# Graph attention with residual and layer norm: the order of mask, normalisation, statistics, folds and code transposes within a step

## The diff under test

In each step three orders change. ScalarE masks the adjacency first and normalises the finished rows afterwards. VectorE does divisor, residual, neighbours' factors and the first statistics instruction before the low half of x, unpacks after the variance, and moves the fold behind the weights and the pack behind the low half of the values. TensorE turns the codes after the x transpose and the projection. No instruction is added or removed.

```diff
 TensorE
-                    if at.split and c % 2 == 0:
-                        code_pair(at.G * 2 + 2 + c // 2, c // 2, m)
-
                     if at.xpose or at.proj:
                         wait(pe, xT_ok, n + 1)
                     ...
                     if at.first_pair is not None:
                         code_pair(at.first_pair, at.first_pair, at.first_pair * 2)
+                    if at.split and c % 2 == 0:
+                        code_pair(at.G * 2 + 2 + c // 2, c // 2, m)
                     if at.main:
 ScalarE
-                    if at.main and at.after_first:
-                        normalise(at)
                     if at.mask:
                         ...
                             adj_q[:, slot], ACT.Sign, bias=consts[:, 5:6]).then_inc(mask_ok, 1)
+                    if at.main and at.after_first:
+                        normalise(at)
 VectorE
                     if rows.on:
                         rows.divisor()
-                    if at.fold:
-                        fold(at.G * 2 + (c + 5) // 2, (c + 5) // 2 % 2)
+                        rows.residual()
+                    if at.split:
+                        first = ...
+                        quad = neighbours(c, first)
+                    if rows.on:
+                        rows.moments()
                     if at.xpose:
                         x_low(1 - i, n + 1)
-                    if at.fold:
-                        pack(at.G * 2 + (c + 5) // 2, (c + 5) // 2 % 2)
                     if rows.on:
-                        rows.residual()
-                    if at.split:
-                        first = ...
-                        quad = neighbours(c, first)
-                        unpack(c, at.G * 2 + 2 + c // 2, m)
-                    if rows.on:
-                        rows.moments()
                         rows.variance()
                         rows.check()
                     if at.split:
+                        unpack(c, at.G * 2 + 2 + c // 2, m)
                         if c == 0:
                             wait(dve, s1_in[1 - gpar], ...)
                         weights(c, m, 1 - gpar, quad)
+                    if at.fold:
+                        fold(at.G * 2 + (c + 5) // 2, (c + 5) // 2 % 2)
                     if at.proj:
                         ...
                                                        op0=ALU.mult, op1=ALU.subtract).then_inc(lo_ok, 1)
+                    if at.fold:
+                        pack(at.G * 2 + (c + 5) // 2, (c + 5) // 2 % 2)
```

More of the change, by code:

```diff
@@ L802, in group @@
                         rows.divisor()
-                    if at.fold:
-                        fold(at.G * 2 + (c + 5) // 2, (c + 5) // 2 % 2)
-                    if at.xpose:
-                        x_low(1 - i, n + 1)
-                    if at.fold:
-                        pack(at.G * 2 + (c + 5) // 2, (c + 5) // 2 % 2)
-                    if rows.on:
                         rows.residual()
@@ L814, in group @@
                         quad = neighbours(c, first)
-                        unpack(c, at.G * 2 + 2 + c // 2, m)
                     if rows.on:
                         rows.moments()
+                    if at.xpose:
+                        x_low(1 - i, n + 1)
+                    if rows.on:
                         rows.variance()
```

## What the kernel has to compute

```python
Wh = einsum('bnd,od->bno', h, W)
s1 = Wh @ a1
s2 = Wh @ a2
e = leaky_relu(s1[:, :, None] + s2[:, None, :], negative_slope=0.2)
e = where(adj > 0, e, NEG_INF)
attention = softmax(e, axis=-1)
h_prime = einsum('bij,bjd->bid', attention, Wh)
x = layernorm(x + h_prime)
```

## Baseline

| what | value |
|---|---|
| time, median of 3 runs | 1027.42 us (1026.06 to 1028.72) |
| the profiled execution: its own time / its span | 1029.44 us / 1027.6 us |
| TensorE matmul busy | 884.7 us (86%) |
| VectorE busy | 783.6 us (76%), 128 steps |
| ScalarE busy | 520.4 us (51%) |
| GpSimd busy | 162.1 us (16%) |
| HBM traffic | 188 GB/s over the span, 194.48 MB in DMA packets |
| mean granted TensorE clock | 0.935 |
| ScalarE masks (L626): first and last start | 43.1 and 981.9 us, 124 of them, 2582 ns each |
| TensorE idle before the code transposes, until VectorE's unpack L765 | 105.6 us, 50 times |
| VectorE idle until the mask / until the x copy on ScalarE | 100.3 us, 59 times / 88.6 us, 55 times |

### Profiler output for the unedited kernel

One profiled execution on the slowest core, in us unless ns is written; L12 is line 12 of the kernel. 1 busy time (PEld: TensorE's weight loads), 2 busy tenths in 40 slices (PEclk: granted clock), 3 DMA queues, 4 the chain that ended last, 5 costly groups with the idle time before them and its releaser, 6 DMA issues.

```text
span 1027.6 us, 22454 instructions
## 1 busy us (share of the span) xinstructions
PE 884.7 (86%) x7316; PEld 748.6 (73%) x7316; DVE 783.6 (76%) x2014; ACT 520.4 (51%) x775; POOL 162.1 (16%) x582
## 2 busy tenths in 40 slices
PE   6598898798798888898888988889988889888997
PEld 4387787687687777687777777768777777777776
DVE  4877777777787777677777877777877777888882
ACT  5554455455555545554554554555455455454431
POOL 0001111111111111111111111111111111111111
PEclk9689998999999999899899999989998999999999
DMA  9898777877777878758777778776788687698411
GB/s 322 122 265 187 212 195 177 219 173 192 223 180 191 207 164 208 221 150 225 178 187 208 190 186 206 180 220 196 173 204 195 163 227 209 162 220 194 156 42 42
DMA packets 141032, 194.48 MB, mean 189 GB/s; under 512 B 21536, under 2 KB 71456, under 8 KB 140960
## 3 DMA queue, kind: packets, MB, share of 16 engines
q1 hardware_dynamic: 107168, 176.70, 67.2%
q10 hardware_dynamic: 33792, 16.85, 7.1%
HBM read 176.69 MB, written 16.84 MB: 188 GB/s over the span
## 4 chain that ended last, share of the span: by engine, by line
issue 55%; POOL 13%; ACT 12%; DVE 7%; PE 5%; POOLq 2%; ACTq 1%; DVEq 0%
ACT mask L626 10%; POOL rs L418 6%; POOL nm L420 2%; POOL nb L422 2%; POOL ve L415 2%; DVE ps_e L765 2%; POOLq L262 1%; PE acc L508 1%; PE acc L506 1%; PE acc L510 1%; DVE w L780 1%; DVE yb L708 1%; POOL words L407 1%; ACT xT L593 1%; DVE st L714 1%
## 5 line engine op out<-in xcount | busy, mean ns | idle before, releaser
L508 PE MATMUL acc<-v,w 128*128 128x257 f16 x2048 | 575.4, 281 | 0.0
L506 PE MATMUL acc<-v,w 128*128 128x257 f16 x2048 | 572.3, 279 | 0.0
L510 PE MATMUL acc<-v,w 128*128 128x257 f16 x2048 | 567.8, 277 | 0.0
L780 DVE SCALAR_TENSOR_TENSOR w<-s1r,cq,ps_e 128x512 f32<-128x512 f32 x512 | 348.0, 742 | 2.7
L626 ACT ACTIVATE mask<-adj_q,consts 128x2048 uint8<-128x2048 int32 x124 | 320.2, 2582 | 23.4 <-ACT yb L577 22.7
L577 ACT ACTIVATE yb<-yb,nb,rs 128x256 f32<-128x256 f32 x128 | 76.9, 601 | 444.7 <-POOL nb L422 444.7
L506 PEld LDWEIGHTS acc<-v,w 128*128 128x128 f16 x2048 | 203.9, 100 | 35.7
L510 PEld LDWEIGHTS acc<-v,w 128*128 128x128 f16 x2048 | 206.7, 101 | 31.2
L508 PEld LDWEIGHTS acc<-v,w 128*128 128x128 f16 x2048 | 204.2, 100 | 31.0
L455 PE MATMUL ps_c<-ident,code 128*128 128x128 f32 x128 | 31.7, 335 | 116.4 <-DVE ps_e L765 105.6
L415 POOL TENSOR_TENSOR ve<-mv,consts 128x1 f32<-128x1 f32 x128 | 24.5, 192 | 665.9 <-DVE mv L720 665.9
(11 more groups left out here) (63 smaller groups left out, 436.6 us busy)
## 6 DMA issues: line engine op xcount, KB each, us to landing
adj_q<-in_adj SPq DMA_DIRECT2D x128, 1024.0 KB, 6.8
xr<-in_x SPq DMA_DIRECT2D x34, 512.0 KB, 9.4
out_y<-yb ACTq DMA_DIRECT2D x32, 512.0 KB
xg<-in_x SPq DMA_DIRECT2D x31, 512.0 KB, 9.3
s1r<-s_rows SPq DMA_DIRECT2D x31, 256.0 KB, 8.2
s_rows<-words ACTq DMA_DIRECT2D x32, 2.0 KB
w_sb<-in_L_gnn_W SPq DMA_DIRECT2D x1, 256.0 KB, 2.7
a_sb<-in_L_gnn_a SPq DMA_DIRECT2D x1, 2.0 KB, 2.5
```

Source lines behind the costliest of these rows:

```text
L506: mm = pe.matmul(out, w_half[:, gpar, t, HIGH, c * P:(c + 1) * P], v[:, par, t, HI, 0:DV], start=(t == 0), stop=False)
L508: mm = pe.matmul(out, w_half[:, gpar, t, HIGH, c * P:(c + 1) * P], v[:, par, t, LO, 0:DV], start=False, stop=False)
L510: mm = pe.matmul(out, w_half[:, gpar, t, LOW, c * P:(c + 1) * P], v[:, par, t, HI, 0:DV], start=False, stop=(t == NT - 1))
L780: last = nc.vector.scalar_tensor_tensor(out=w[:, slot, c * TQ + j], in0=s1r[:, slot], scalar=cq[:, c % 2, j:j + 1], in1=edge_bytes[:, j * ...
```

## Expected

A ring through VectorE, GpSimd and ScalarE was taken to bound; without the mask in it, coupled engines take 6.5 us a step. Savings of 121 and 13 us from 1027 give about 893; predicted 892 us, between 868 and 935.

## Timing with the edit

Change in run time: -12.7%.

The kernel with the change took 896.73 us (median of 4 runs, 891.73 to 900.07) beside 1026.74 us for the kernel before: a ratio of 0.8727, 95% interval 0.8675 to 0.8779. It is 130 us faster. The profiled execution of the changed kernel took 891.73 us, with a span of 889.9 us.

The account below looks back on a forecast made before the run.

Parts of the forecast that it names:

- The ring as the bound: VectorE statistics, GpSimd, ScalarE normalisation, mask, x copy, back to VectorE: said to set 7.63 us a step.
- the mask's way out of it: On ScalarE, the mask ahead of the normalisation: 2.56 us leave the ring; residual and statistics stop waiting for the x copy.
- TensorE's wait at the codes: TensorE's code transposes waited 3.19 us for VectorE's unpack; said to hang on the ring through three engines.
- fewer gaps would keep TensorE at full clock: On TensorE: fewer gaps should also hold the full clock; no separate size was given.
- the shortened ring: After the mask moves, a ring of about 4 us is left, so the engines' own work bounds.
- 6.3 us a step for TensorE: TensorE's work: 5.32 us accumulation, 1.1 us transposes and projection at full clock, half a us less in odd steps.
- 6.5 us for the coupled engines: Step of TensorE (about 6.3 us) and VectorE (6.12 us) coupled by semaphores, taken as 6.5 us.
- The old pace: Step of the kernel before, taken as 7.63 us from the table.
- The sum: Whole kernel: 1027 minus 134, about 893 us, with the opening 45 us unchanged.
- the main part: About 110 steps with projection were to save 1.1 us each, 121 us.
- the last 18 steps: The last 18 steps were to save some 0.7 us each, 13 us.
- the strongest way to slowness: Late pack delays TensorE's code transpose: 3 us gap every second step plus 3 us slow clock, about 1040 us; slower 0.04.

## Review

### Why the prediction was right, and where its terms were off

The main cause is the order on ScalarE. Before, VectorE's statistics of a step, GpSimd's scale and bias, ScalarE's normalisation, its 2.6 us mask, its x copy, and VectorE's low half, residual and unpack up to the next statistics stood in a ring, some 7.8 us round (15.55 us in two steps), longer than the work of any engine in a step. Putting the mask ahead of the normalisation, alone, took the kernel from 1027.53 to 872.14 us. That it was a ring and not an engine's load was shown by length: one more power of 0.63 us a step on GpSimd, 16% busy, made the kernel before 71 us slower (its pair went from 15.55 to 16.80 us) and the changed one some 3 us, inside the noise (12.68 to 12.69 us a pair).

**The ring as the bound, and the mask's way out of it.** The prediction said that a ring and no engine sets the pace, and that TensorE's wait at the codes only hangs on it. Both were right. With the code transposes alone moved behind the projection the kernel took 1026.55 us, a ratio of 0.999; the wait went over in part to the x transpose. It also said that fewer gaps would keep TensorE at full clock: the mean granted clock rose from 0.935 to 0.977. That the shortened ring takes some 4 us is measured by no run; they show only that it no longer sets the pace.

By the Trainium skill, page "Perfetto Trace Analysis", section "Identifying the Most-Contended Engine", the most-contended engine is the one with the highest occupancy and is to be optimized first; for TensorE's headroom it looks at the use of its peak and the busy share of the weight loads, not at that of the matmuls. Before the change the busy shares were 76% for VectorE, 73% for TensorE's weight loads and 51% for ScalarE. No run here made one engine's work shorter, but the gain of 155 us came from reordering ScalarE, so in this case occupancy did not point at the path.

**The new pace.** The prediction took 6.3 us a step for TensorE: an accumulation of 5.32 us, 1.1 us of transposes and projection, and half a us less than that in odd steps; and 6.5 us for the coupled engines. With ScalarE's part alone an even step of TensorE took 6.43 us and an odd one 6.21, 6.32 on average. So 5.32 and 1.1 were right, and the odd step is only 0.22 us shorter; the terms as given come to 6.17 us and had been rounded up to 6.3. The changed kernel's median pair was 12.68 us, 6.34 a step, so the added 0.2 us for coupling was too much in the steady state: over 110 steps some 18 us in the kernel's favour. The old pace was taken too low as well: 7.63 us is an average that has the faster last steps in it, and the median pair of the first 112 steps was 15.55 us, 7.78 a step. So the steady gain was 1.4 us a step and not 1.1, 161 us over 112 steps.

**What took it back.** The sum had no term for places where the pace breaks. In the changed kernel the first 112 steps took 734.2 us (60.59 to 794.78), of which 56 pairs at the median of 12.68 make 710.1; 24.1 us are above it. In the kernel before 112 steps took 869.0 us against 870.8 for 56 pairs at its median. So 161 us of steady gain less 26 make 135 us gained in these steps, where the prediction had 121.

Some 15 of the 24 us lie at two turns of the program's outer loop, where a pair took 20.25 and 20.36 us. They were there before too (19.65 and 17.73 us beside 15.55), but the pairs right behind them were shorter (13.67 and 13.65 us).

Most of the other 9 us lie at every sixteenth step, and these were made by the change. VectorE's new order reads the neighbours' factors (cq, L771) right behind the residual. Every sixteenth step it needs factors that come from a projection of the same step, through ScalarE and GpSimd, and these are not ready. In the changed kernel:

```profile
252.27 0.83 PE L484 MATMUL ps_w<-wt_hl,xT 128*128 128x259 f16 x6
...
253.85 0.21 POOL L404 TENSOR_TENSOR words<-qc,down 128x8 f32 x1 [4.61 <-ACT qc L611]
...
254.62 0.17 DVE L771 TENSOR_SCALAR cq<-words 128x4 f32 x1 [1.68 <-POOL words L407]
...
260.25 0.48 DVE L750 SCALAR_TENSOR_TENSOR code<-mask,bits 128x256 int32<-128x256 int32 x1
...
260.86 0.43 PE L455 MATMUL ps_c<-ident,code 128*128 128x128 f32 x2 [1.55 <-DVE code L750]
```

VectorE stands 1.68 us, its whole step is later by that, the pack at its end too, and TensorE stands 1.55 us until the pack is done. VectorE has seven such waits, 10.8 us together, one in every sixteen steps. With ScalarE's part alone it has six, 2.7 us together, and the starts of every second projection of TensorE are 12.62 to 12.64 us apart, with no break but the opening and the two turns. With fold and pack alone put back ahead in the changed kernel, VectorE has the same wait, and TensorE does not feel it:

```profile
256.01 0.17 DVE L771 TENSOR_SCALAR cq<-words 128x4 f32 x1 [1.69 <-POOL words L407]
...
260.53 0.38 PE L455 MATMUL ps_c<-ident,code 128*128 128x128 f32 x2
```

So it takes both, the factors read early and the pack late. No run put the factors back alone.

**Luck in the number.** The spans of the two profiled executions differ by 137.7 us: 134.8 in the first 112 steps, 1.8 in the last 16, and 1.1 in the opening. The prediction had 121, 13 and nothing, 134 together. It was some 14 us too low in the main part and 11 too high in the last; these nearly cancel, and that 892 us came so near 896.73 is in part luck.

**The last steps.** The prediction had the last 18 steps save 0.7 us each, 13 us. From the 113th reciprocal to the end, 16 steps, the kernel before took 96.9 us and the changed one 95.1 us: 1.8 us. In proportion this was the worst term. With ScalarE's part alone the same stretch took 88.4 us. The cause is the strongest way to slowness that the prediction named, at another size: the pack, now the last instruction of VectorE's odd step, gates TensorE's code transpose, this gates the accumulation, and this the next step of VectorE. One round of this second ring at the end of the changed kernel, from the view of the chain that ended last (start us, us, what), between two reciprocals that are two steps apart:

```profile
819.02 0.18 DVE rd L699
...
822.09 2.06 DVE w L779 x3
824.14 0.67 DVE mask L742
824.84 0.50 DVE code L750
825.38 0.44 PE ps_c L455 x2
825.82 0.11 PE acc L505
...
831.04 0.12 PE acc L509
831.18 0.18 DVE rd L699
```

From 819.02 the chain stays on VectorE until the pack ends at 825.34, then goes to TensorE's codes and accumulation, and is back at VectorE at 831.18. The two engines take turns where they could overlap: 12.16 us, against the 10.86 us of the kernel with ScalarE's part alone. With fold and pack alone put back ahead in the changed kernel, the stretch took 88.0 us and the kernel 876.61 us.

In the main part the same ring is 12.68 us, as long as TensorE's 12.63, so it costs 0.05 us a pair and leaves nothing to catch up a stop with; with fold and pack back ahead the starts of TensorE's projections are 12.62 to 12.64 us a pair apart again (once 12.84) between the opening, the two turns and the last 16 steps. Of TensorE's 12 waits for the pack, 14.6 us in all, 2 are in the opening; 5, of 1.00 to 2.37 us, stand where VectorE had waited for the neighbours' factors (8.0 us together); 5, of 1.0 to 1.1 us, stand in the last 16 steps. With ScalarE's part alone there are none but the 2 in the opening. The prediction priced this wait at 3 us in every second step with the half clock behind it, some 148 us; it came in five even steps of the 56 in the main part and in five of the eight late ones, and behind the late ones the granted clock stayed at its higher level.

How the 25 us divide can be read from the traces. The profiled spans of the changed kernel and of the one with ScalarE's part alone are 19.6 us apart. Of this 6.7 lie in the last 16 steps, 2.8 in the steadily longer pair (0.05 x 56), 8.0 in TensorE's five waits behind VectorE's waits for the factors, and some 2.5 at the two turns of the loop; these come to 20.0. The first three hang on the late pack: with it back ahead they are gone. That kernel still took 6.8 us more in its first 112 steps than the one with ScalarE's part alone; some 4 of them lie in one pair of the opening, where TensorE waited 3.21 us for x data from a DMA (0.68 us in the other). Why that wait differs between the two is open.

**What VectorE's part bought.** It also shortens the first ring: alone it gave 939.76 us, through the residual and unpack that no longer stand in it. But as the mask's move already makes the ring short enough, nothing was left for it to gain. The gains of two cures for one ring didn't add here; their costs did. With VectorE's part alone TensorE's x transpose and projection, 0.89 us, stand in the pack's ring, between the codes and the accumulation, and the pair took 13.57 us against 12.68 us in the changed kernel. So moving the codes behind them, worth nothing alone, seems to be what pays once the pack is late; this is read from the timelines, and no run adds that move alone to VectorE's part.

### What to carry to other kernels

When each engine has idle time in a steady pace, look for a ring: follow one result through the engines until it meets itself a step later, and add up the pieces. Take the longest piece that does not belong to the ring's data out of the engine's list between two that do (here a mask between a normalisation and a copy). Then ask of each instruction that was pushed to the end of a step who waits for it in the next: a producer at the end of a list and its consumer ahead of the next engine's main work make two engines take turns. Ask of each instruction that was pulled forward whether its input is ready in every step: here it was not in one of sixteen. And try the parts of a change alone: here one of three gave 155 us, and all three 130.

### What the runs showed of the hardware that was not expected

At two places of the loop TensorE and VectorE both stop, with no releaser in the profile. In the changed kernel (timelines of TensorE and VectorE):

```profile
577.97 0.43 PE L447 MATMUL ps_x<-ident,xg 128*128 128x128 f32 x2 [3.88 <-issue]
```

```profile
575.93 0.48 DVE L750 SCALAR_TENSOR_TENSOR code<-mask,bits 128x256 int32<-128x256 int32 x1
582.37 0.17 DVE L699 RECIPROCAL rd<-acc 128x1 f32<-128x1 f32 x1 [5.96 <-issue]
```

TensorE stands 3.88 us here and 4.91 us at 366.59; with ScalarE's part alone it was 3.93 us (at 572.05) and 5.00 us (363.89), in the kernel before 4.32 us (676.82) and 5.10 us (427.87): the same steps and a like size in the three. In the other kernels such stops of TensorE lie between 2.93 and 5.18 us, and in two of them only one is marked. Behind the stop the granted clock falls. The pair of steps takes 7.6 us longer than its neighbours: beside the stop and the slow stretch VectorE's 1.68 us wait for the neighbours' factors is in it. The busy time of each engine in 4 us stretches of the changed kernel; the column behind POOL is the granted clock:

```profile
574.00:578.00 4.00, 0.12 (x2) 0.03 (x1) 2.40 (x5) 0.00 (x0) 0.00 (x0) 1.00 0.99 264
578.00:582.00 4.00, 4.00 (x25) 3.10 (x26) 0.00 (x0) 3.19 (x5) 0.00 (x0) 0.67 0.93 328
582.00:586.00 4.00, 3.68 (x29) 2.78 (x28) 3.43 (x13) 1.13 (x2) 1.11 (x4) 0.90 0.56 150
```

A clock of 0.67 over the stretch is part of it at 1.2 GHz and part at 2.4. The stops lie where the program passes from one round of its outer loop to the next. By the Trainium skill, page "Runtime: NRT & Kernel Launch", section "Instruction fetch mechanics", a taken branch to code that is not at hand forces a fetch before execution goes on; the stops would agree with that, but no run here tried it, and their cause stays open.
